# Own attention of a mixture-of-experts layer: the order of four score products, their maxima, and five products of ones

### Which function is being tuned?

```python
def moe_proj(p):
    y = jnp.einsum('nc,ech->neh', x, p)
    return jnp.einsum('ne,neh->nh', w, y)
q = moe_proj(q_proj).reshape(b, t, -1)      # x is (2, 1024, 128): t = 1024, h = 128
k = moe_proj(k_proj).reshape(b, t, -1)
v = moe_proj(v_proj).reshape(b, t, -1)
scores = jnp.einsum('bth,bsh->bts', q, k) / jnp.sqrt(h)
attn = jax.nn.softmax(scores, axis=-1)
o = jnp.einsum('bts,bsh->bth', attn, v).reshape(n, h)
z = jnp.einsum('ne,nh->enh', w, o)
out = jnp.einsum('enh,ehc->nc', z, o_proj)
x = _layernorm(x + out, axis=-1)
```

### What was edited?

`SCORE_ORDER` gives the score products a new order, (u, i) = (1, 0), (0, 0), (0, 1), (1, 1). The first of them is issued ahead of the last keys' transposes. In each product the matmul with the keys' low part goes from second to last place, and for the second half of the keys the wait for the low parts stands ahead of that matmul alone. Five products of a 128x128 tile of ones, in a bank that nobody reads, follow the four score products. VectorE takes the first maximum ahead of the last keys' low part and the others behind it.

```diff
--- before.py
+++ after.py
@@ -76,6 +76,7 @@
 MOST_SIDES = max(len(o) for o in SIDES)
 SIDE_Z = ((0, 1), (0, 3), (1, 1))
 LAST = NT // 2 - 1
+SCORE_ORDER = ((1, 0), (0, 0), (0, 1), (1, 1))
 Y_BANKS = (2, 3, 6, 7, 4, 5)
 Z_ORDER = ((0, 0), (0, 1), (0, 2), (1, 0), (0, 3), (1, 1), (1, 2), (1, 3))
 Z_BANKS = (2, 3, 5, 0, 1, 7, 2, 3)
@@ -1061,20 +1062,21 @@
                         product(y_bank(p, e, u)[:, 0:width], op_hi[:, at], op_lo[:, at], e * W3, width).then_inc(y_ps, 1)
                     if e == 7 and p:
                         to_channels(p - 1)
-            last_to_channels()
-
 
             def scores1(u, i):
                 dst, at, own = bank(4 + 2 * u + i), slice(i * QN, (i + 1) * QN), slice(u * P, (u + 1) * P)
-                pe.wait_ge(k_lo_set, (2, LAST)[i])
+                if (u, i) == SCORE_ORDER[0]:
+                    pe.wait_ge(q_lo_set, 1)
+                    pe.wait_ge(k_lo_set, 2)
+                    pe.wait_ge(y_sum, sums_until(LAST, E - 3, 0))
                 if i:
+                    pe.wait_ge(kq_sb, LAST + 1)
+                pe.matmul(dst, qT_hi[:, own], kT_hi[:, at], start=True, stop=False)
+                pe.matmul(dst, qT_lo[:, own], kT_hi[:, at], start=False, stop=False)
+                if i:
+                    pe.wait_ge(k_lo_set, LAST)
                     pe.wait_ge(k_lo_last, 1)
-                if u == 0 and i == 0:
-                    pe.wait_ge(q_lo_set, 1)
-                    pe.wait_ge(y_sum, sums_until(NT // 2 - 1, E - 1, 1))
-                pe.matmul(dst, qT_hi[:, own], kT_hi[:, at], start=True, stop=False)
-                pe.matmul(dst, qT_hi[:, own], kT_lo[:, at], start=False, stop=False)
-                pe.matmul(dst, qT_lo[:, own], kT_hi[:, at], start=False, stop=True).then_inc(sc_ps, 1)
+                pe.matmul(dst, qT_hi[:, own], kT_lo[:, at], start=False, stop=True).then_inc(sc_ps, 1)
 
             def probs_T(u, i):
                 pe.wait_ge(p_set, 2 * u + i + 1)
@@ -1094,9 +1096,11 @@
                                    start=(kb == 0), stop=(kb == KB - 1))
                 mm.then_inc(o_ps, 1)
 
-            for i in range(2):
-                for u in range(OWN):
-                    scores1(u, i)
+            scores1(*SCORE_ORDER[0])
+            last_to_channels()
+            for u, i in SCORE_ORDER[1:]:
+                scores1(u, i)
+            keep_warm(bank(2), 5)
             for u in range(OWN):
                 for i in range(2):
                     probs_T(u, i)
@@ -1611,19 +1615,26 @@
                     dve.tensor_tensor(qT_lo[:], bank(0)[:, 2 * P:4 * P], qT_hi[:].bitcast(F32), ALU.subtract).then_inc(
                         q_lo_set, 1)
 
-            at = slice(2 * LAST * P, 2 * (LAST + 1) * P)
-            dve.wait_ge(kq_sb, LAST + 1)
-            dve.tensor_tensor(kT_lo[:, at], bank(LAST % 2)[:, 0:2 * P], kT_hi[:, at].bitcast(F32),
-                              ALU.subtract).then_inc(k_lo_last, 1)
-            for i in range(2):
-                for u in range(OWN):
-                    dve.wait_ge(sc_ps, OWN * i + u + 1)
-                    link(dve.reduce_max(row_max[:, u, i:i + 1], bank(4 + 2 * u + i), AX_X))
-                    if i == 0:
-                        link(dve.tensor_scalar(row_shift[:, u, 0:1], row_max[:, u, 0:1], -scale_moe, None, ALU.mult))
-                    else:
-                        dve.tensor_scalar(row_shift[:, u, 1:2], row_max[:, u, 1:2], -scale_moe, row_shift[:, u, 0:1],
-                                          ALU.mult, ALU.min).then_inc(shift_set, 1)
+            def last_keys_lo():
+                at = slice(2 * LAST * P, 2 * (LAST + 1) * P)
+                dve.wait_ge(kq_sb, LAST + 1)
+                dve.tensor_tensor(kT_lo[:, at], bank(LAST % 2)[:, 0:2 * P], kT_hi[:, at].bitcast(F32),
+                                  ALU.subtract).then_inc(k_lo_last, 1)
+
+            def score_max(n):
+                u, i = SCORE_ORDER[n]
+                dve.wait_ge(sc_ps, n + 1)
+                link(dve.reduce_max(row_max[:, u, i:i + 1], bank(4 + 2 * u + i), AX_X))
+                if i == 0:
+                    link(dve.tensor_scalar(row_shift[:, u, 0:1], row_max[:, u, 0:1], -scale_moe, None, ALU.mult))
+                else:
+                    dve.tensor_scalar(row_shift[:, u, 1:2], row_max[:, u, 1:2], -scale_moe, row_shift[:, u, 0:1],
+                                      ALU.mult, ALU.min).then_inc(shift_set, 1)
+
+            score_max(0)
+            last_keys_lo()
+            for n in range(1, 2 * OWN):
+                score_max(n)
             for n in range(3):
                 u, i = n // 2, n % 2
                 dve.wait_ge(pt_ps, n + 1)
```

### What did one profiled run look like?

The page is one execution under the profiler, slowest core; times in us unless marked ns, Lnnn a source line. Parts: engine busy times, 40 slices in busy tenths (PEclk is TensorE's granted clock), DMA queues, the critical chain, the costliest instruction groups (busy, mean ns, idle before and its releaser), DMA issues.

```text
span 343.2 us, 7339 instructions; the slowest of 8 cores (340.3 to 343.2 us)
## 1 busy us (share of the span) xinstructions
PE 316.9 (92%) x2852; PEld 192.8 (56%) x2852; DVE 264.4 (77%) x440; ACT 210.0 (61%) x450; POOL 106.5 (31%) x164
## 2 busy tenths in 40 slices
PE   8999999999999999999999988799789999999891
PEld 6545434333333333333335365697578989999680
DVE  1896889999999999999993037588468698777745
ACT  2664887988888888888887832314433536443431
POOL 1500043244432344000000015420041598667013
PEclk9999999999999999999999999899999999999896
DMA  6893000000000000000000060770000000000000
GB/s 166 94 323 115 3 2 2 4 1 3 2 3 3 1 3 3 2 2 2 1 3 3 1 125 0 171 192 13 6 2 3 0 2 0 4 1 2 0 0 15
DMA packets 7864, 10.94 MB, mean 32 GB/s; under 512 B 1555, under 2 KB 6803, under 8 KB 7318
## 3 DMA queue, kind: packets, MB, share of 16 engines
q1 hardware_dynamic: 7296, 9.20, 11.2%
q0 software_dynamic: 384, 1.05, 1.1%
q10 hardware_dynamic: 150, 0.23, 0.4%
HBM read 7.01 MB, written 0.13 MB: 21 GB/s over the span
## 4 chain that ended last, share of the span: by engine, by line
PE 58%; ACT 14%; DVE 11%; DMA 8%; issue 4%; SPq 2%; POOL 1%; POOLq 0%; DVEq 0%; ACTq 0%
PE ps_lo L669 11%; PE ps_lo L691 11%; ACT probs L1207 10%; DMA q<-mrow 8%; PE ps_lo L758 4%; PE ps_hi L1000 3%; PE ps_hi L1001 3%; PE ps_hi L1002 3%; PE ps_hi L648 2%; SPq L363 2%; PE ps_lo L1000 2%; PE ps_lo L1002 2%; PE ps_lo L1001 2%; PE ps_hi L1093 1%; ACT heads L1120 1%
## 5 line engine op out<-in xcount | busy, mean ns | idle before, releaser
L1375 DVE TENSOR_REDUCE mx<-ps_hi 128x2 f32<-128x1024 f32 x128 | 154.3, 1224 | 11.4 <-PE ps_hi L648 9.4
L1207 ACT ACTIVATE probs<-ps_lo 128x512 f32<-128x512 f32 x256 | 136.6, 598 | 26.8 <-PE ps_lo L669 24.7
L691 PE MATMUL ps_lo<-probs,v_all 128*32 128x256 f32 x1024 | 81.6, 390 | 4.9 <-ACT heads L1120 4.9
L669 PE MATMUL ps_lo<-q,k 32*128 32x512 f32 x256 | 72.2, 495 | 1.2
L648 PE MATMUL ps_hi<-k,q 32*128 32x512 f32 x256 | 61.3, 451 | 0.3 <-DVE mx L1375 0.2
L669 PEld LDWEIGHTS ps_lo<-q,k 32*128 32x128 f32 x256 | 29.9, 181 | 53.7 <-ACT probs L1207 27.2
L691 PEld LDWEIGHTS ps_lo<-probs,v_all 128*32 128x32 f32 x1024 | 20.7, 108 | 43.6 <-ACT probs L1207 34.3
L456 POOL TENSOR_SCALAR mx_parts<-mx_whole 128x8 fp32r<-128x8 f32 x16 | 3.7, 233 | 121.5 <-DVE mx_whole L1382 72.5
L528 POOL TENSOR_TENSOR tok_side<-tok_side,y_scaled 128x256 f32<-128x256 f32 (+1 forms) x36 | 28.3, 814 | 8.5 <-ACT y_scaled L1304 8.5
L1606 DVE SCALAR_TENSOR_TENSOR tok<-ps_hi,w_rt,tok 128x256 f32<-128x256 f32 (+1 forms) x52 | 23.9, 509 | 7.0 <-PE ps_hi L1002 6.4
L648 PEld LDWEIGHTS ps_hi<-k,q 32*128 32x128 f32 x256 | 25.1, 182 | 4.7 <-DVE mx L1375 2.0
(11 more groups left out here) (312 smaller groups left out, 462.9 us busy)
## 6 DMA issues: line engine op xcount, KB each, us to landing
w_raw<-w_exp SPq DMA_DIRECT2D x4, 1024.0 KB, 11.6
q_rep<-qk_p SPq DMA_DIRECT2D x12, 128.0 KB, 3.6
k_rep<-qk_p POOLq DMA_DIRECT2D x8, 128.0 KB, 3.4
x0T<-x_t SPq DMA_DIRECT2D x2, 256.0 KB, 3.7
q<-mrow SPq DMA_DIRECT2D x32, 4.0 KB
q_rep<-seg_rows SPq DMA_DIRECT2D x2, 256.0 KB, 4.5
k_rep<-seg_rows SPq DMA_DIRECT2D x2, 256.0 KB, 5.1
k_rep<-qk_p SPq DMA_DIRECT2D x4, 128.0 KB, 3.5
```

Of the source, the lines that this page charges most:

```text
L669: pe.matmul(score0_bank(n, s), k0[rows, k_at:k_at + P], q0[rows, q_at:q_at + QN], start=True, stop=True, tile_position=(first, 0)).then_in ...
L691: mm = pe.matmul(o_bank()[32 * r:32 * r + 32, 0:OW], v_all[:, at:at + 32], probs[:, n % P_RING, r * OW:(r + 1) * OW], start=(kb == 0), sto ...
L1207: act.activation(probs[:, n % P_RING, a * QN:(a + 1) * QN], score0_bank(n, a), ACT.Exp).then_inc(s0_free, 1)
L1375: dve.reduce_max(mx0[:, j % 2, c, :, i], max0_banks(m).rearrange("p (h n) -> p h n", h=2), AX_X).then_inc(max0_done, 1)
```

### How long did it take before?

| what | us |
|---|---|
| time, median of three runs | 346.84 |
| time, lowest and highest | 346.38, 347.68 |
| span of the profiled execution, slowest core (core 5) | 343.2 |
| spans of its cores 0 to 7 | 342.1, 340.3, 342.3, 341.9, 341.8, 343.2, 341.6, 342.8 |
| mean granted TensorE clock of these cores, share of full | 0.991, 0.995, 0.987, 0.990, 0.992, 0.982, 0.992, 0.990 |
| TensorE busy in the span | 316.9 (92%) |
| VectorE busy in the span | 264.4 (77%) |
| ScalarE busy in the span | 210.0 (61%) |

### Did it help?

The kernel needs nearly the same time, 0.43% less.

On the same chip the changed kernel takes 345.94 us (median of 15 executions) where the kernel before takes 347.54; the ratio is 0.9957, 95% interval 0.9942 to 0.9971. It is faster, by 1.6 us in the medians. In a second set of executions the same pair gave 343.40 (6 executions) against 345.53 us (17), ratio 0.9936 (0.9921 to 0.995).

What follows compares the result with a forecast made beforehand. In the own attention VectorE's score maxima, not TensorE, were taken as the limit, and the slowest core as ending the kernel. 346.84 - 0.8 (VectorE) - 0.8 (clock) = 345.2 us, range 344.0 to 346.5 us.

Steps and rivals of the forecast that it cites:

- two terms of 0.8 us: Own attention: 0.8 us from VectorE's maxima on every core, and 0.8 of up to 1.5 us from holding TensorE's clock.
- One maximum and its shift leave the path: VectorE's score maxima: one taken ahead of the last keys' low part saves 0.86 us; other low-part reordering hides under VectorE.
- The product ahead of the transposes fits the gap: Before the last keys' transposes: three moved matmuls, about 0.7 us, start in the 0.54 us gap, delaying transposes at most 0.1 us.
- Five ones delay nothing: Before the probabilities' transposes: five products of ones last 1.1 us, less than the roughly 1.5 us remaining, so delay nothing.
- The ones hold the clock: Transposes of the probabilities and outputs: the ones may keep TensorE's clock, up to 1.5 us on cores where it falls.
- The slowest core gains 0.8 us of the clock's 1.5: Kernel end: the slowest core sets it and cores already holding clock gain only 0.8 us, so 0.8 of 1.5 us counts.
- The way to the other side: Output products: ones merely shift the clock's fall there, 3.57 us more at half clock, 349.6 us; slower by over 0.5%: 0.07.

### Why was the prediction right, and where it missed?

The forecast was 345.2 us, in a range of 344.0 to 346.5, a fall of 1.6 us. Measured were 345.94 us against 347.54 on the same chip, a fall of 1.6 us, and 2.1 us in a second set of executions. The chances were split evenly between faster by over 0.5% and within it, and the two ratios, 0.9957 and 0.9936, lie on either side of that bound. That the fall of the first set agrees to a tenth is partly luck: of its two terms of 0.8 us, the one for VectorE had the right size from half of its cause, and the one for the clock was put down to the products of ones, which turned out not to be needed.

**Main cause.** The new order of the scores, with the low parts moved to last place and without the products of ones, brings all of the gain that can be told: 343.70 us with it alone, 343.40 with the whole change, 345.53 before, and the spans of the cores of the first two agree within 0.02 us in the mean. It acts twice. It takes 0.85 us off VectorE's row of maxima on every core (from the start of the last keys' transposes to the probabilities' first ones 5.55 us before, 4.70 after, at full clock), and it holds TensorE's clock where it fell before, which is worth another 1.2 to 1.5 us on those cores (23.4 to 23.6 us from the last keys' transposes to the last normalisation on fallen cores, 22.15 on others; 21.3 to 21.4 on all after).

**One maximum and its shift leave the path: right in size, not in its condition.** The forecast took 0.86 us from two starts of VectorE and got 0.85 us. But it counted the moved maximum alone and took the rest of the reordering for hidden. With the keys' low part put back in second place, and its wait ahead of the whole product, the stretch grew by 0.37 us (5.07 us) and VectorE idled 0.40 us ahead of the third maximum. So the maximum taken ahead of VectorE's last low part gives 5.55 - 5.07 = 0.48 us without the low part in last place, and that place gives the other 0.37. It gives them on top of the moved maximum; it was not run on the kernel before by itself.

**The product ahead of the transposes fits the gap: right.** The start of the last projection matmul and the start of the transposes lie 0.80 to 0.83 us apart on every core at full clock, with the product between them as without it (0.82 us); at most 0.1 us of delay was allowed for.

**Five ones delay nothing: right.** They were put at 1.1 us against 1.5 us of room; the trace shows 1.28 us with their last one's tail. The room was smaller than put, 1.31 us of idle time without them, and 0.2 us of it is left behind them. Added alone to the kernel before they leave 0.54 us.

**The ones hold the clock: the step that missed.** They can: alone on the kernel before they turned five fallen cores of eight into none and took 0.9 us off (344.64 against 345.53 us). But in the changed kernel they had nothing left to do. Without them TensorE stands idle 1.31 us ahead of the probabilities' transposes and the clock is 1.00 behind it on all eight cores. The forecast saw that the shorter way through VectorE would leave less idle time (it put it at roughly 1.5 us), but used that only to make sure that the ones would fit, and never asked whether it holds the clock by itself. Two ones alone behind the scores of the kernel before, which leave 1.2 us and the gap of 0.54 us ahead of the last keys' transposes open, also held all eight cores; three ones in that gap alone, with 1.66 us left, did not, and two cores fell. So the length of this one idle stretch bears on the fall. Whether the filled gap makes a fall rarer too, two cores of eight against five, is open. Why 1.66 us fells one core and not its neighbour is not settled. The page "TensorE: Matmul & The Clock Gate" of the Trainium skill (Part 1) describes the gate as one that recent activity opens, with half and full as its levels. The trace agrees on the levels: the kernel before shows 0.50 in whole windows of fallen cores (cores 0, 2, 4 and 6, from 323.6 to 325.4 us) and 1.00 on the same cores from 328 to 334 us.

**The slowest core gains 0.8 us of the clock's 1.5: about right.** The 4.6 us that stood for the outputs of the fallen core is the length of a window, but the chain of that core has 4.59 us for them, so the 1.5 us holds. In the second set of executions the mean of the slowest core's span fell from 343.08 to 341.22 us, that is 1.86 us; less the 0.85 of VectorE it is 1.0 us. The mean over all cores fell from 341.77 to 340.35, 1.4 us. The medians fell 2.1 us in that set and 1.6 us in the first; what makes the half microsecond between the two was not isolated, but in the first set cores 0 to 3 of the changed kernel had a lower mean clock (0.969 to 0.985) than the others in fourteen of fifteen executions, and whether the kernel before met the same there is not on record.

**The way to the other side did not come.** Half clock over all the output products would have given 349.6 us. With the change the output products took 3.57 us in the chain of every core, as on the cores that held their clock before.

### What carries over to other kernels?

Price each part of a change against the profile that the other parts leave, filler work above all: here the shorter wait (1.31 us idle instead of 1.66) had already done the work of five products of ones, worth 0.9 us alone. When partial products accumulate into one bank, issue last the one whose operand comes last and put its wait ahead of it alone; that was worth 0.37 us of a 0.85 us gain here, where the next engine stood waiting for the product. For a kernel timed by its slowest core, look at every core: the clock fell on five of eight before the change, and the slowest core gained more than the core average (1.86 against 1.4 us).

### What was not expected of the hardware?

A fall of the clock came after an idle stretch of only 1.66 us, on five of eight cores of one execution and on two of eight with the gap ahead filled, and never behind this stretch in the profiles with 1.31 us or less (48 cores in six profiles). Once fallen, a core lost 1.2 to 1.5 us, nearly as much as the idle stretch itself.

A second such place stands in every kernel here, and the change leaves it alone. Ahead of a group of transposes near 218 us TensorE idles 1.93 to 1.94 us on every core, and behind it the clock fell to 0.50 on 34 of the 64 cores of the eight profiles. Core 5 of the kernel before, its timeline and a window:

```profile
218.22 1.12 PE L710 MATMUL ps_lo<-ident_sb,xa 128*128 128x128 f32 x4 [1.93 <-DVE xa L1427]
```

```profile
219.00:221.00 2.00, 2.00 (x10) 0.50 1.04 261
```

It fell there on four of eight cores of the changed kernel's second profile; their spans are 340.7 to 341.3 us, those of the other four 339.5 to 339.7. So the slowest core of that profile is one that fell there. What a shorter idle stretch in this place would bring was not run.
